# Down products of the mixture layer as three float32r products, with activations split on scalar, GpSimd and vector

### What is the reference?

```python
x = _layernorm(x + attention(x, w_qkv, w_proj, b_proj))
shared_out = (silu(xf @ sw1) * (xf @ sw3)) @ sw2           # 128 -> 256 -> 128
s = sigmoid(xf @ router_w.T)                               # 8 experts
topk_idx = top_k(s + router_bias, 2)
comb = one_hot(topk_idx) weighted by s_sel / s_sel.sum()   # [tokens, 8]
h = gelu(einsum('nd,edh->neh', xf, ew1))                   # 8 x (128 -> 128)
y = einsum('neh,ehd->ned', h, ew2)
routed_out = einsum('ned,ne->nd', y, comb)
x = _layernorm(x + shared_out + routed_out)
```

### Which lines change?

The ten down products of a chunk (now counted as two of the shared block and eight experts) become three float32r matmuls each. Scalar rounds each activation tile to its high part by a copy into a ring of six tiles. The low part, tile minus high part, goes into a second ring of six: GpSimd makes seven of ten and vector three (numbers 1, 4 and 7). The down weights are split by vector during the last rounds of the attention. Down products run seven places behind the up products, the transposes of the sum come later, and several tiles move into memory that the attention has left free. Vector no longer carries the last scalings of a chunk over into the next.

```diff
@@ -634,14 +634,13 @@
             pool.wait_ge(var_in[which], n + 1)
             pool.tensor_tensor(rstd_2[:, which], ve_2[:, which], neg_half[:], ALU.pow).then_inc(std_out[which], 1)
 
-        wide = parts[:].bitcast(F32).rearrange("p a b n -> p (a b n)")
         narrow = [t[:].rearrange("p a n -> p (a n)") for t in (q_sb, k_sb)]
         HALF_E = E // 2
 
         def comb_of(n, e):
 
             if n % CH == 0:
-                return wide[:, e * NC:(e + 1) * NC]
+                return qk_all[:, e // 2, 0, e % 2 * NC:(e % 2 + 1) * NC]
             return narrow[e // HALF_E][:, e % HALF_E * NC:(e % HALF_E + 1) * NC]
 
         def spread_comb(sp, n):
@@ -650,11 +649,19 @@
             sp.wait_ge(comb_stored[u], 16 * CT * (b + 1))
             row = comb_rows[n].rearrange("j i -> (j i)")
             if u == 0:
-                sp.dma_start(wide[:, 0:E * NC], row.partition_broadcast(P)).then_inc(comb_in[u], 16)
+                sp.dma_start(qk_all[:, 0:E // 2, 0, :],
+                             row.partition_broadcast(P).rearrange("p (a n) -> p a n", n=N)).then_inc(comb_in[u], 16)
             else:
                 for i in range(2):
                     sp.dma_start(narrow[i][:, 0:HALF_E * NC],
                                  row[i * HALF_E * NC:(i + 1) * HALF_E * NC].partition_broadcast(P)).then_inc(comb_in[u], 16)
+
+        late_parts = parts[:].rearrange("p a b n -> p (a b n)")
+        e2_hi, e2_lo = late_parts[:, 0:E * C], late_parts[:, E * C:2 * E * C]
+        s2_hi, s2_lo = (late_parts[:, (2 * E + i * SB) * C:(2 * E + (i + 1) * SB) * C] for i in range(2))
+        freed_q = qk_all[:, :, 0, :]
+        freed_v = v_w[:].rearrange("p u t j r -> p (u t j r)").rearrange("p (i n) -> p i n", n=NC)
+        RING = 6
 
         STATS_STEPS, GATES_STEPS, EXP_STEPS = 3, 11, 2
         FRONT_STEPS = 2 * (STATS_STEPS + GATES_STEPS + EXP_STEPS)
...
@@ -922,6 +927,15 @@
                                           ALU.mult).then_inc(o_norm, 1)
                         if w < 2 and not last:
                             split_parts(dve, b + 1, w, True)
+                        if last and w in (3, 7):
+                            dve.wait_ge(q_stored, 16 * PRODUCTS * B)
+                            dve.wait_ge(k_stored, 16 * PRODUCTS * B)
+
+                            src, hi, lo = ((e2[:].rearrange("p e c -> p (e c)"), e2_hi, e2_lo),
+                                           (s2[:].rearrange("p s c -> p (s c)"), s2_hi, s2_lo))[w // STAGES]
+                            dve.tensor_copy(hi, src).then_inc(w_split, 1)
+                            dve.wait_ge(w_split, 2 * (2 + w // STAGES) + 1)
+                            dve.tensor_tensor(lo, src, hi, ALU.subtract).then_inc(w_split, 1)
                         if first and w == 2:
 
                             dve.wait_ge(weights_in, 16 * WEIGHTS)
@@ -936,12 +950,13 @@
                 unrolled(B, body)
 
         with ExitStack() as ctx:
-            sig = sb("sig", [P, 2, NC], ctx=ctx)
-            silu = sb("silu", [P, 2, NC], ctx=ctx)
-            gated = sb("gated", [P, SB, NC], ctx=ctx)
-            act_h = sb("act_h", [P, 4, NC], ctx=ctx)
+            hi_ring = sb("hi_ring", [P, RING, NC], F32R, ctx=ctx)
+            lo_ring = sb("lo_ring", [P, RING, NC], F32R, ctx=ctx)
+            sig, silu = freed_v[:, 0:2], freed_v[:, 2:4]
+            act_h = freed_q[:, 4:6].rearrange("p b (i n) -> p b i n", n=NC)
+            gated = freed_q[:, 6].rearrange("p (i n) -> p i n", n=NC)
+            o_t = freed_q[:, 7].rearrange("p (i t c) -> p i t c", i=2, t=CT)
             u2T = sb("u2T", [C, NC], ctx=ctx)
-            o_t = sb("o_t", [P, 2, CT, C], ctx=ctx)
             xh = sb("xh", [C, 2, NC], F32R, ctx=ctx)
             xl = sb("xl", [C, 2, NC], F32R, ctx=ctx)
             x_hi_out = sem("x_hi_out", ctx)
...
@@ -959,8 +977,9 @@
             normed = sem("normed", ctx)
             stored = [sem(f"t_stored{i}", ctx) for i in range(2)]
             block = ctx.enter_context(nc.Block())
-            DOWNS = 1 + E
-            LAG = 6
+            DOWNS = SB + E
+            LAG = 7
+            BY_DVE = (1, 4, 7)
             H_BANKS = (1, 2, 3, 4)
             Y_BANKS = (5, 6)
             OUT_BANK = 7
@@ -968,6 +987,16 @@
 
             def banks(i):
                 return psum[:, i].rearrange("p (t c) -> p t c", t=CT)
+
+            def operand(d):
+
+                return gated[:, d] if d < SB else act_h[:, (d - SB) % 4 // 2, (d - SB) % 2]
+
+            def lo_made(u, d):
+
+                if d in BY_DVE:
+                    return h_lo_dve, len(BY_DVE) * u + BY_DVE.index(d) + 1
+                return h_lo_pool, (DOWNS - len(BY_DVE)) * u + d + 1 - sum(x < d for x in BY_DVE)
 
             @block.sync
             def _(sp):
@@ -997,15 +1026,33 @@
                     wait(pool, up, UPS * (n - 1))
                     pool.tensor_tensor(xl[:, n % 2], x1T(n), xh[:, n % 2], ALU.subtract).then_inc(x_lo_out, 1)
 
+                def h_lo(u, d):
+
+                    item = DOWNS * u + d
+                    pool.wait_ge(h_hi_out, item + 1)
+                    wait(pool, down, item + 1 - RING)
+                    pool.tensor_tensor(lo_ring[:, item % RING], operand(d), hi_ring[:, item % RING],
+                                       ALU.subtract).then_inc(h_lo_pool, 1)
+
                 split_lo(0)
                 for n in range(CHUNKS):
                     if n < CH:
                         add_bias(pool, n, 16 * B)
                         power(pool, EARLY + n, 0)
                     if n:
+                        for d in (8, 9):
+                            h_lo(n - 1, d)
+                    h_lo(n, 0)
+                    h_lo(n, 2)
+                    if n:
                         power(pool, n - 1, 1)
+                    for d in (3, 5):
+                        h_lo(n, d)
                     if n + 1 < CHUNKS:
                         split_lo(n + 1)
+                    h_lo(n, 6)
+                for d in (8, 9):
+                    h_lo(CHUNKS - 1, d)
                 power(pool, CHUNKS - 1, 1)
 
             @block.tensor
@@ -1032,16 +1079,17 @@
 
                 def fall(u, n):
 
-                    y = psum[:, Y_BANKS[u % 2]]
+                    y, item = psum[:, Y_BANKS[u % 2]], DOWNS * u + n
                     if n == 0:
                         wait(pe, summed, u - 1)
-                        pe.wait_ge(gated_out, SB * (u + 1))
-                        for s in range(SB):
-                            mm = pe.matmul(y, s2[:, s], gated[:, s], start=(s == 0), stop=False)
-                    else:
-                        pe.wait_ge(scaled, E * u + n)
-                        mm = pe.matmul(y, e2[:, n - 1], act_h[:, (n - 1) % 4], start=False, stop=(n == E))
-                    mm.then_inc(down, 1)
+                    whi, wlo, at = (s2_hi, s2_lo, n) if n < SB else (e2_hi, e2_lo, n - SB)
+                    whi, wlo = whi[:, at * C:(at + 1) * C], wlo[:, at * C:(at + 1) * C]
+                    hi, lo = hi_ring[:, item % RING], lo_ring[:, item % RING]
+                    pe.wait_ge(h_hi_out, item + 1)
+                    pe.matmul(y, whi, hi, start=(n == 0), stop=False)
+                    pe.matmul(y, wlo, hi, start=False, stop=False)
+                    pe.wait_ge(*lo_made(u, n))
+                    pe.matmul(y, whi, lo, start=False, stop=(n == DOWNS - 1)).then_inc(down, 1)
 
                 def turn_sum(u):
 
@@ -1068,7 +1116,7 @@
                             fall(u, n - LAG)
                         elif u and n < DOWNS + LAG - UPS:
                             fall(u - 1, n + UPS - LAG)
-                        if u and n == LAG - 1:
+                        if u and n == DOWNS + LAG - UPS + 1:
                             turn_sum(u - 1)
                 for n in range(UPS - LAG, DOWNS):
                     fall(CHUNKS - 1, n)
@@ -1082,6 +1130,13 @@
                     wait(act, up, UPS * (n - 1))
                     act.activation(xh[:, n % 2], x1T(n), ACT.Copy).then_inc(x_hi_out, 1)
 
+                def h_hi(u, d):
+
+                    item = DOWNS * u + d
+                    act.wait_ge(*((gated_out, SB * u + d + 1) if d < SB else (scaled, E * u + d - SB + 1)))
+                    wait(act, down, item + 1 - RING)
+                    act.activation(hi_ring[:, item % RING], operand(d), ACT.Copy).then_inc(h_hi_out, 1)
+
                 split_hi(0)
                 for u in range(CHUNKS):
                     for s in range(SB):
@@ -1090,19 +1145,24 @@
                         wait(act, silu_out, SB * u + s - 1)
                         act.activation(sig[:, s % 2], psum[:, H_BANKS[2 * s % 4]], ACT.Tanh,
                                        scale=0.5).then_inc(sig_h, 1)
+                        if u:
+                            h_hi(u - 1, E + s)
                     for e in range(E):
                         if e == E // 2 + 1 and u + 1 < CHUNKS:
                             split_hi(u + 1)
```

(44 more changed lines are left out.)

### What did one profiled run look like?

One profiled execution on the slowest core, in us unless ns is written; L12 is line 12 of the kernel. 1 busy time (PEld: TensorE's weight loads), 2 busy tenths in 40 slices (PEclk: granted clock), 3 DMA queues, 4 the chain that ended last, 5 costly groups with the idle time before them and its releaser, 6 DMA issues. The chain is left out here.

```text
span 1344.8 us, 20162 instructions
## 1 busy us (share of the span) xinstructions
PE 1283.9 (95%) x7964; PEld 522.6 (39%) x7964; DVE 474.3 (35%) x1309; ACT 1087.7 (81%) x1278; POOL 99.6 (7%) x110
## 2 busy tenths in 40 slices
PE   7779999999999999999999999999997889999997
PEld 4423223333333333333333333333332556666664
DVE  4402102222321322232132323213132677666665
ACT  5559999999999999999999999999996333333332
POOL 0000001000000100000010000001000111111111
PEclk9979999999999999999999999999998899999999
DMA  6515111310411131041123104113100223333330
GB/s 208 160 39 165 48 51 53 110 37 29 130 29 49 63 110 37 29 130 29 37 75 111 37 29 126 33 36 112 43 9 32 95 81 140 141 141 138 136 141 24
DMA packets 45313, 108.24 MB, mean 80 GB/s; under 512 B 7456, under 2 KB 26784, under 8 KB 42144
## 3 DMA queue, kind: packets, MB, share of 16 engines
q1 hardware_dynamic: 44064, 102.72, 23.5%
q10 hardware_dynamic: 1152, 4.19, 0.9%
HBM read 73.08 MB, written 33.82 MB: 79 GB/s over the span
## 5 line engine op out<-in xcount | busy, mean ns | idle before, releaser
L884 ACT ACTIVATE p_sb<-psum 128x1024 f32<-128x1024 f32 x1024 | 940.9, 1085 | 17.3 <-PE psum L794 17.3
L810 PE MATMUL psum<-p_sb,v_w 128*32 128x512 f32 x4096 | 547.4, 607 | 0.7 <-ACT p_sb L884 0.7
L794 PE MATMUL psum<-q_sb,k_sb 32*128 32x512 f32 x2048 | 373.4, 496 | 11.4 <-ACT p_sb L884 11.4
L794 PEld LDWEIGHTS psum<-q_sb,k_sb 32*128 32x128 f32 x2048 | 159.8, 182 | 390.9 <-ACT p_sb L884 352.1
L1100 ACT ACTIVATE act_h<-psum 128x512 f32<-128x512 f32 x128 | 76.5, 598 | 119.5 <-PE psum L1021 117.9
L914 DVE COPY o_sb<-psum 128x512 f32<-128x512 f32 x64 | 44.3, 691 | 363.7 <-PE psum L810 363.7
L1021 PE MATMUL psum<-xh,w_hi 128*128 128x512 f32 x192 | 136.1, 709 | 7.9 <-POOL xl L998 7.9
L1043 PE MATMUL psum<-act_h,e 128*128 128x512 f32 x256 | 133.2, 604 | 7.9 <-DVE act_h L1124 7.9
L810 PEld LDWEIGHTS psum<-p_sb,v_w 128*32 128x32 f32 x4096 | 80.7, 108 | 127.3 <-issue 123.2
L917 DVE RECIPROCAL r_sb<-psum 128x16 f32<-128x16 f32 x64 | 16.5, 257 | 223.1 <-PE psum L818 223.1
L635 POOL TENSOR_TENSOR rstd<-ve,neg_half 128x4 f32<-128x4 f32 x32 | 38.9, 1214 | 604.7 <-DVE ve L563 604.7
(11 more groups left out here) (101 smaller groups left out, 786.2 us busy)
## 6 DMA issues: line engine op xcount, KB each, us to landing
q_sb<-q_rows SPq DMA_DIRECT2D x32, 512.0 KB, 3.7
parts<-comb_rows SPq DMA_DIRECT2D x8, 2048.0 KB, 7.1
q_rows<-parts SPq DMA_DIRECT2D x24, 512.0 KB, 5.0
k_rows<-parts SPq DMA_DIRECT2D x24, 512.0 KB, 5.2
k_sb<-k_rows SPq DMA_DIRECT2D x128, 96.0 KB
q_sb<-comb_rows SPq DMA_DIRECT2D x8, 1024.0 KB, 4.5
k_sb<-comb_rows SPq DMA_DIRECT2D x8, 1024.0 KB, 6.7
x_sb<-in_xT ACTq DMA_DIRECT2D x8, 512.0 KB, 5.2
```

Source lines behind the costliest of these rows:

```text
L794: mm = pe.matmul(psum[:, 2 * slot(p) + hh], k_sb[rows, u, t * P:(t + 1) * P].bitcast(F32R), q_sb[rows, u, c * NC:(c + 1) * NC].bitcast(F32 ...
L810: mm = pe.matmul(psum[32 * j:32 * j + 32, 6 + o % 2], v_w[:, u, t, j, :], p_sb[:, s % EXP_SLOTS, j, :], start=(t == 0), stop=(t == NT - 1))
L884: act.activation(p_sb[:, s % EXP_SLOTS, 2 * pair:2 * pair + 2, :], psum[:, 2 * slot(p):2 * slot(p) + 2, :], ACT.Exp).then_inc(exps, 1)
```

### What were the times without the change?

| | |
|---|---|
| Time before, median of 3 (range) | 1347.13 us (1347.08 to 1348.02) |
| Time of the profiled execution | 1346.46 us, span 1344.8 us |
| TensorE, scalar busy share of the span | 95%, 81% |
| Vector, GpSimd busy share of the span | 35%, 7% |
| Granted TensorE clock, mean | 0.984 |
| One chunk of the last stage (from a GpSimd split of x at 1103.62 us to the next at 1120.99 us) | 17.37 us |
| GpSimd's subtraction for the low part of x, shortest and longest | 1262 and 1767 ns |
| GpSimd's power, in the last chunk | 1.01 us |
| Busy in 1180 to 1220 us: TensorE, vector, scalar, GpSimd | 40.00, 27.56, 14.79, 5.96 us |

### Faster or slower?

New time over old: 1.0548, so slower.

The changed kernel took 1422.42 us (median of 4, 1418.48 to 1423.03) against 1347.58 us before on the same chip: ratio 1.0548, 95% interval 1.0528 to 1.0569. The profiled execution has a span of 1421.4 us, 76.6 us more than before.

The account below looks back on a forecast made before the run. The prediction took VectorE, colliding with GpSimd over SBUF, to bound a last-stage chunk at some 18.4 us. It summed 1347 + 14 (fourteen chunks) + 6 (two chunks) + 3 (drain) = 1370 us, range 1340 to 1400.

Parts of the forecast that it names:

- TensorE set the pace before, and three passes cost 0.70 us against 0.86: Last stage: TensorE runs without gaps; a down product falls from 0.86 to 0.70 us, saving 1.6 us a chunk.
- the forecast bound: Last stage: TensorE's limit with ten three-pass down products, about 15.8 us a chunk instead of 17.37.
- Scalar has room for ten more copies: Last stage: ten added scalar copies a chunk, 0.6 us each, fall on an engine with room.
- GpSimd and VectorE exclude each other: Last stage: their SBUF work does not run side by side; together it holds the path 15.8 us a chunk.
- perfect overlap: Last stage: VectorE's 6.5 us of other work runs wholly under GpSimd's 9.2 us, giving 16.7 us a chunk.
- the 6.5 us of overlap: Last stage: VectorE's PSUM readers and statistics, about 6.5 us a chunk, can overlap GpSimd; a third or more is missed.
- with VectorE setting the pace: Last stage: VectorE limits a chunk to some 18.4 us while TensorE waits.
- The sum: Last stage chunk: VectorE's 14 us plus GpSimd's 9.2 minus 6.5 overlap is 16.7, some 18.4 with overlap missed.
- perhaps at a lower clock: Last stage: TensorE, waiting for VectorE, may run at a lower clock; no size given.
- Steady chunks lose 1.0 us each, the first two 3 each, the end 3: Last stage: fourteen chunks lose 14 us, two with attention leftovers about 3 each, the longer final drain about 3.
- The forecast direction, slower: Whole kernel: slower than before, chance 0.75; faster 0.20, within 0.2% 0.05.
- The best case named: Last stage: GpSimd works mostly under VectorE's PSUM operations; chunk about 16.3 us, kernel 1336 us; faster given 0.20.

### Why was the prediction wrong?

The four kernels that differ in two things alone settle the cause. Some names first: a low part is what is left of an activation tile after its float32r rounding, numbered 0 to 9 in a chunk; the split of x makes the same two parts of the next chunk's input; the power is GpSimd's step of the second norm. Kernel time, and in brackets a steady chunk (first Tanh of chunk 3 to first Tanh of chunk 15, divided by 12):

| | GpSimd's low parts as changed | GpSimd's low parts replaced by an operation as long, over 128x6 |
|---|---|---|
| queues as changed | 1422.4 us (21.97) | 1392.9 us (20.46) |
| split of x first (on scalar and GpSimd), power behind low part 3 | 1357.7 us (17.11) | 1331.1 us (15.76) |

Order costs 64.7 us in the one column and 61.8 in the other; the collision of GpSimd and VectorE over SBUF costs 29.5 or 26.7 us. The main cause of the measured loss of 74.8 us is the order: GpSimd, which executes its list strictly in turn, held a wait for the second norm's statistics ahead of a ready low part, and the split of x for the next chunk behind low parts that this chunk had yet to produce. The lateness also went round through scalar: each Gelu reuses the tile of four experts earlier and waits for its low part. Waits of the Gelus for GpSimd came to 57.4 us in the twelve steady chunks, after the reordering to 15.9. TensorE waited for GpSimd twice a chunk (48.5 us in the twelve steady chunks, 4.0 us a chunk), and after the longer wait worked about 6 us at half its clock. With the same instructions in another order those waits were gone from the steady chunks and the clock was full there.

Point by point:

- *TensorE set the pace before, and three passes cost 0.70 us against 0.86.* Right. With no low parts made, TensorE stayed full in the steady chunks and a chunk took 15.70 us against 17.37; the forecast bound was about 15.8. The kernel then took 1317.1 us. The Trainium skill ("FP8 and Floating Point Precision", TensorE Precision Notes) counts true float32 as four passes through the array. The trace comes near it: 0.86 us against 0.23 for a float32r pass, 3.7 times as much.
- *Scalar has room for ten more copies.* Right: in the kernel with all ten copies and no low parts scalar was busy 27.73 us of 40 and TensorE never waited for it.
- *GpSimd and VectorE exclude each other.* Right as a mechanism: in the changed kernel a multiply over SBUF took 1.78 us instead of 0.68 and ended 0.54 us after GpSimd's subtraction. The Trainium skill ("SBUF — State Buffer", SBUF: two separate sides) says that a VectorE operation with two SBUF inputs and a GpSimd operation that reads SBUF hold the shared ports exclusively, each for its whole instruction. For the wide subtractions the trace agrees with that (the 0.54 us above). For a narrow GpSimd operation it does not: two multiplies over SBUF took their normal 1.28 us together beside a power of 1.39 us, and the measurement decides. The size was put too high: the forecast had 16.7 us a chunk with perfect overlap and 18.4 with some of it missed, 2.6 us over the TensorE bound of 15.8, where the collision was measured at 1.4 to 1.5 us. Its own words do not give 18.4 either: a third of the 6.5 us of overlap is 2.2, which makes 18.9.
- *"with VectorE setting the pace"*: this step failed. In the changed kernel VectorE was busy 31.52 of 40 us, GpSimd 23.93, TensorE 33.44: nobody set the pace by being full. The sum added up busy times and exclusion and put the waits in GpSimd's queue at nothing; they and the clock behind them cost 4.9 us a chunk (21.97 against 17.11 us with the queues reordered). Only then did VectorE come near to setting the pace, busy 38.10 of 40 us: the sum fitted that kernel better than the one it was made for. It should have followed one chunk through GpSimd's new list: statistics, power, low part 3, low part 5, split of x, next chunk. Before the change the split of x ended at 1192.05 us, 2.1 us before TensorE began the next chunk with the row below, so its place in the list cost nothing; with seven more operations in the list it did.

```profile
1194.18 0.79 PE L1021 MATMUL psum<-xh,w_hi 128*128 128x512 f32 x1
```

- *"perhaps at a lower clock"* was named but given no price. The mean granted clock in the steady chunks was 0.90, before 1.00. TensorE's waits explain 4.0 us of the 6.3 by which a chunk exceeds 15.70. The rest, 2.2 us, is about what twelve passes at half the clock cost, as they were counted after one stall (12 x 0.2 = 2.4, an estimate).
- *Steady chunks lose 1.0 us each, the first two 3 each, the end 3.* Measured 4.6 a chunk, 5.5 and 5.1 for the first two, and 5.4 from the last chunk's start to the end. The steady chunks are the miss; why the end grew was not tested.
- The forecast direction, slower, held, but in the steady chunks not for the reason given: with the collision left in and the queues reordered a chunk took 17.11 us, less than the 17.37 before. The forecast time, 1370 us in 1340 to 1400, was 52 us too low. The best case named, a chunk of 16.3 us and a kernel of 1336, does not follow from the forecast's own terms: with its 9 us for the first chunks and the end it is 1341.

What stays open: moving the power alone gave nothing (1425.2 us), moving the split of x alone was not tried, so the share of the 64.7 us that belongs to it by itself is not known, and neither is the share of scalar's part of that move. In the reordered kernel VectorE is busy 38.10 us of 40 and the chunk still beats the old one (17.11 against 17.37), yet the kernel is 10 us slower than before; the start times put that in the first chunks (chunk 3 starts at 1119.52 us against 1108.64). From the first Tanh to there TensorE was idle 18.4 us, before the change 7.9. The largest of its waits there were 8.2 us for two low parts of GpSimd and 4.8 us for a gated product of VectorE; no run changed these alone.

### What carries over to other kernels?

When work is moved to an engine that was idle, write down its new list in order and ask of each entry what it waits for and who waits behind it: an engine that is only 60% busy can hold up everyone if one entry waits for a late result. Put work for the next round whose inputs are long ready at the head of the list, and an entry that waits for a chain of small steps behind the ready ones. If removing a wait brings nothing, look at where the next wait grew before dropping the theory.

### What did the runs show of the hardware?

- A GpSimd subtraction over 128x512 took 1.26 to 1.30 us undisturbed against 0.68 for VectorE's. Splitting the low parts between the two was slower than giving all ten to VectorE in the first order (1422.4 against 1370.2 us), and faster once GpSimd's and scalar's queues were reordered (1357.7 us).
- How long a GpSimd operation runs is not how long it blocks VectorE. In the kernel with narrow operations in the first order, two multiplies over SBUF, 1.28 us together, ran undelayed although a GpSimd power of 1.39 us began 0.16 us after the first of them and outlasted the second (start, length of each):

```profile
1187.63 1.28 DVE L1196 TENSOR_TENSOR qk_all<-qk_all 128x512 f32<-128x512 f32 x2
```

```profile
1187.79 1.39 POOL L635 TENSOR_TENSOR rstd<-ve,neg_half 128x4 f32<-128x4 f32 x1 [0.58 <-DVE ve L563]
```

- The collision is not limited to operations with two SBUF inputs. In chunk 0 of the changed kernel the first norm's four scalings, with one wide SBUF input each (mean and rstd are one number a partition), took 4.01 us while GpSimd made three low parts; the same four took 1.12 us undisturbed before the change:

```profile
1051.92 3.94 POOL L1034 TENSOR_TENSOR lo_ring<-qk_all,hi_ring 128x512 fp32r<-128x512 f32 x3
1052.19 4.01 DVE L578 TENSOR_SCALAR u<-u,mean,rstd 128x128 f32<-128x128 f32 x4
```

- After a stall of 2.8 us, with full clock before it, TensorE ran at 1.2 GHz for about 6 us (granted clock 0.50 from 1206.4 to 1212.4 us), which cost about as much again. In the kernel with low parts on VectorE alone, whose waits from 1150 to 1290 us were 0.7 us or less, the clock there stayed at 1.00.
